# Moving ScalarE's key products, the masked-bias product and a scatter inside a software-pipelined attention loop

**Profile.** How to read it: one execution, slowest core, us unless ns; L and a number is a source line. 1 busy time by engine, 2 the same in 40 slices (tenths; PEclk the granted TensorE clock), 3 DMA queues, 4 the chain that set the end, 5 groups by cost and what they waited for, 6 DMA issues and landing times.

```text
span 564.9 us, 15531 instructions
## 1 busy us (share of the span) xinstructions
PE 488.5 (86%) x4183; PEld 374.8 (66%) x4184; DVE 389.7 (69%) x1384; ACT 365.0 (65%) x793; POOL 360.9 (64%) x606
## 2 busy tenths in 40 slices
PE   2779999977889988889988899886979999999992
PEld 1679999963445554555554555544568999999992
DVE  6868888723568777888777897788776555555540
ACT  1679999976677667776668676675455445554550
POOL 5748778823323477777777777777477765555662
PEclk9999999997699999999999999998899999999996
DMA  9546666700000000000000000000367422222220
GB/s 302 162 125 183 168 182 187 214 1 1 1 1 2 2 11 11 21 21 16 17 14 17 20 19 10 18 16 18 91 178 174 133 82 72 68 63 69 69 62 6
DMA packets 32636, 39.91 MB, mean 71 GB/s; under 512 B 5296, under 2 KB 19250, under 8 KB 32578
## 3 DMA queue, kind: packets, MB, share of 16 engines
q1 hardware_dynamic: 27648, 30.43, 19.7%
q0 software_dynamic: 4256, 8.53, 4.5%
q10 hardware_dynamic: 674, 0.27, 0.2%
HBM read 29.88 MB, written 9.66 MB: 70 GB/s over the span
## 4 chain that ended last, share of the span: by engine, by line
PE 58%; DVE 15%; issue 10%; ACT 7%; POOL 6%; DMA 1%; SPq 0%; POOLq 0%; DVEq 0%; ACTq 0%
PE bank L809 11%; PE bank L797 11%; PE bank L842 8%; PE bank L722 5%; POOL rs L416 4%; PE bank L824 3%; PE bank L914 3%; PE bank L901 3%; DVE mx L1263 3%; PE bank L735 3%; PE bank L870 3%; ACT xs L676 3%; PE bank L859 3%; PE bank L915 3%; DVE xs L1234 2%
## 5 line engine op out<-in xcount | busy, mean ns | idle before, releaser
L842 PE MATMUL bank<-xs,qt 128*64 128x512 f32 x256 | 72.6, 646 | 21.6 <-ACT xs L676 19.9
L534 POOL DMA_INDIRECT out<-eo_b,er_b x53 | 57.0, 1075 | 41.5 <-DVE eo_b L1205 23.5
L436 POOL DMA_INDIRECT rows<-row,pos x64 | 65.5, 1024 | 24.0 <-issue 23.4
L636 ACT ACTIVATE pt<-bank 128x512 f32<-128x512 f32 x64 | 38.0, 593 | 64.0 <-PE bank L870 63.8
L1263 DVE TENSOR_REDUCE mx<-bank 128x8 f32<-128x512 f32 x64 | 44.0, 688 | 50.7 <-PE bank L845 48.8
L809 PE MATMUL bank<-w_sb,xs 128*128 x552 | 73.2, 276 | 0.9 <-DVE xn_area L1205 0.9
L722 PE MATMUL bank<-tok_area 128*128 128x128 f32 x512 | 70.0, 280 | 0.0
L809 PEld LDWEIGHTS bank<-w_sb,xs 128*128 128x128 f32 x552 | 67.2, 192 | 1.5 <-issue 1.3
L722 PEld LDWEIGHTS bank<-tok_area 128*128 128x128 f32 x512 | 64.8, 195 | 1.4
L623 ACT ACTIVATE xs<-bank 128x512 f32<-128x512 f32 x69 | 41.2, 597 | 36.3 <-PE bank L797 36.2
L1010 DVE BATCH_NORM_STATS2 st<-xs 128x6 f32<-128x128 f32 x256 | 55.0, 278 | 13.4 <-POOL nm L418 8.5
(11 more groups left out here) (192 smaller groups left out, 1046.1 us busy)
## 6 DMA issues: line engine op xcount, KB each, us to landing
xs<-in_x SPq DMA_DIRECT2D x64, 256.0 KB, 2.8
tok_out<-in_w SPq DMA_DIRECT2D x16, 256.0 KB, 2.9
er_b<-rows SPq DMA_DIRECT2D x53, 66.0 KB, 1.9
w_sb<-in_w SPq DMA_DIRECT2D x12, 256.0 KB, 5.1
tok_area<-rows SPq DMA_DIRECT2D x16, 66.0 KB, 2.6
rows<-row,pos POOLq DMA_INDIRECT x64, 2.4
out<-eo_b,er_b POOLq DMA_INDIRECT x53, 2.5
rows<-pad SPq DMA_DIRECT2D x12, 66.0 KB
```

What stands on the lines that cost most here:

```text
L436: nc.gpsimd.indirect_dma_start(out=rows[:, :], out_offset=bass.IndirectOffsetOnAxis(ap=pos[:, k, t:t + 1], axis=0), in_=row[:, k, t, 0:ROW ...
L534: nc.gpsimd.indirect_dma_start(out=out, out_offset=bass.IndirectOffsetOnAxis(ap=r[:, TOKEN:TOKEN + 1].bitcast(I32), axis=0), in_=o, in_off ...
L842: mm(sc[s * SEQ:(s + 1) * SEQ, :], qt[:, k, c:c + SEQ], kmix[:, k, :, c:c + SEQ], start=True, stop=False, skip_group_check=True)
```

**Starting point.**

| | us |
|---|---|
| median of three executions | 566.97 (565.29 to 567.43) |
| profiled execution, its own time | 566.85 |
| its span | 564.9 |
| TensorE matmul busy | 488.5 (86%) |
| VectorE busy | 389.7 (69%) |
| ScalarE busy | 365.0 (65%) |
| GpSimd busy | 360.9 (64%) |

**Task.**

```python
q = x @ Wq.T
k = x @ Wk.T
v = (x @ Wv.T).reshape(b, l, h, dh).transpose(0, 2, 1, 3)
scores = jnp.einsum('bld,hd,bsd->bhls', q, mixing, k)
cb = jnp.einsum('bsd,hd->bhs', x, Wb)
scores = (scores + cb[:, :, None, :]) / scale
probs = jax.nn.softmax(scores, axis=-1)
ctx = jnp.einsum('bhls,bhsd->bhld', probs, v)
return ctx.transpose(0, 2, 1, 3).reshape(b, l, d) @ Wd.T + bd
```

**Change tried.** ScalarE's copies of heads 4, 5 and 6 are made at the start of tile 1, right behind the eviction of the keys, ahead of the eviction of the turned exponentials (`pt`) of tile 0; the copy of head 7 moves from tile 3 to the end of tile 2. The eviction of the turned bias (`cbt`) moves ahead of the exponential of tile 2. On GpSimd the product that makes `cbm` moves ahead of the fourth scatter. On TensorE the wait for `cbm` moves from ahead of the first score products to ahead of the bias product that reads it. The number and size of all operations stay the same.

```diff
@@ -478,7 +478,7 @@
                     nc.gpsimd.tensor_tensor(tok_out[:, bass.ds(g * T, T), D:DX], cbf[:, :, H:H + E],
                                             sd2[:, k, :].unsqueeze(2).to_broadcast([P, T, E]), ALU.mult).then_inc(b_g1, 1)
                 if behind:
-                    scatter(u - S6, (par - S6) % 4, (2, 3))
+                    scatter(u - S6, (par - S6) % 4, (2,))
                 if runs(S1):
 
                     g, k = u - S1, (par - S1) % 2
@@ -489,6 +489,8 @@
                         cbt[:, :].rearrange("p (q s) -> p q s", q=2).unsqueeze(2).to_broadcast([CB, 2, H, SEQ]),
                         head_bf[:, :].unsqueeze(1).unsqueeze(3).to_broadcast([CB, 2, H, SEQ]), ALU.mult
                         ).then_inc(b_cbm, 1)
+                if behind:
+                    scatter(u - S6, (par - S6) % 4, (3,))
                 if runs(S4):
                     g, k, kr = u - S4, (par - S4) % 2, (par - S4) % 4
                     v = SMALL3 * g
@@ -628,6 +630,10 @@
 
                 for t in range(T):
 
+                    if t == 1 and runs(S1):
+                        act.wait_ge(b_kt, g1 + 1)
+                        for h in (4, 5, 6):
+                            nc.scalar.activation(kmix[:, k1, h, :], kt[:, k1, :], ACT.Copy, scale=mix_sb[:, h:h + 1])
                     s, tt = (S2, t - 1) if t else (S3, T - 1)
                     if runs(s):
                         n = (u - s) * T + tt
@@ -637,6 +643,10 @@
                                              ACT.Copy).then_inc(b_pt, 1)
                     if t == 2 and runs(0):
                         norm(u, par % 2, (2, 3))
+                    if t == 2 and runs(S1):
+                        need(act, b_cbtr, g1 + 1)
+                        need(act, b_cbm, g1)
+                        nc.scalar.activation(cbt[:, :], bank[2][0:CB, 0:P // 2].bitcast(BF16), ACT.Copy).then_inc(b_cbt, 1)
                     if runs(S2):
                         n = (u - S2) * T + t
                         need(act, b_sub, n + 1)
@@ -662,20 +672,12 @@
                             for odd in range(2):
                                 ins = nc.scalar.activation(v_to(k1, 0, q, odd), v_from(src, q, odd), ACT.Copy)
                         ins.then_inc(b_va, 1)
-                        act.wait_ge(b_kt, g1 + 1)
                     if t == 2 and runs(S5):
                         need(act, c_z, ARGMAX * (g5 + 1))
                         need(act, c_rt, ROUTE * g5)
                         nc.scalar.activation(ze[:, :, :], zx[:, :, :], ACT.Exp).then_inc(c_exp, 1)
                     if t == 2 and runs(S1):
-                        need(act, b_cbtr, g1 + 1)
-                        need(act, b_cbm, g1)
-                        nc.scalar.activation(cbt[:, :], bank[2][0:CB, 0:P // 2].bitcast(BF16), ACT.Copy).then_inc(b_cbt, 1)
-                    if t > 0 and runs(S1):
-                        for h in ((4,), (5, 6), (7,))[t - 1]:
-                            ins = nc.scalar.activation(kmix[:, k1, h, :], kt[:, k1, :], ACT.Copy, scale=mix_sb[:, h:h + 1])
-                        if t == 3:
-                            ins.then_inc(b_kma, 1)
+                        nc.scalar.activation(kmix[:, k1, 7, :], kt[:, k1, :], ACT.Copy, scale=mix_sb[:, 7:8]).then_inc(b_kma, 1)
                     if t == 1 and runs(0):
                         norm(u, par % 2, (0, 1))
                     if t == 3 and runs(0):
@@ -834,13 +836,14 @@
                         if t == 0:
                             need(pe, b_kmv, g + 1)
                             need(pe, b_kma, g + 1)
-                            need(pe, b_cbm, g + 1)
                         need(pe, b_sub, n - 1)
                         sc = bank[4 + t % 2]
                         for s in range(2):
                             c = t * P + s * SEQ
                             mm(sc[s * SEQ:(s + 1) * SEQ, :], qt[:, k, c:c + SEQ], kmix[:, k, :, c:c + SEQ],
                                start=True, stop=False, skip_group_check=True)
+                        if t == 0:
+                            need(pe, b_cbm, g + 1)
                         for s in range(2):
                             ins = mm(sc[s * SEQ:(s + 1) * SEQ, :], of_bf[:, t, :], cbm[:, k, s, :, :], start=False, stop=True,
                                      skip_group_check=True)
```

**Effect.** New time over old: 0.9615, so faster.

| | before | after |
|---|---|---|
| median of four executions | 566.13 us (561.65 to 567.43) | 542.76 us (542.29 to 546.42) |
| span of the profiled execution | 564.9 us | 540.9 us |
| TensorE matmul busy | 488.5 us (86%) | 484.8 us (90%) |
| GpSimd busy | 360.9 us (64%) | 364.0 us (67%) |

The ratio of after to before is 0.9615 (95% interval 0.9546 to 0.9684). The kernel is faster by some 22 us by that ratio, 24.0 us between the two profiled spans.

What follows compares the result with a forecast made beforehand. The prediction took TensorE's stops to bound the 17.13 us iteration, then GpSimd's own work at some 16.1 to 16.5 us. About 0.85 us times 15, or 13 us, off 567 gave 554 us, range 543 to 561 us.

Steps and rivals of the forecast that it cites:

- the mechanism: Before the next group's scores, TensorE's 1.12 us stop for ScalarE's last key product, 19.9 us over 15 times, should go.
- The three key products fit into ScalarE's idle time: On ScalarE ahead of the eviction of tile 0, three moved key products were expected to fit into 2.66 us idle.
- The feared way to a slower kernel: Key products finish after tile 0's turned exponentials are ready; with the fourth scatter earlier, 0.5 us more per iteration, 575 us; slower: 0.05.
- GpSimd takes over as the pace: With TensorE ahead, GpSimd's waits shrink and its own order of work sets the pace at some 16.1 to 16.5 us.
- The forecast's list of GpSimd's waits: GpSimd's waits for others: 0.41 and 0.65 us in the first iteration shown, 0.34 and 0.27 us in the second.
- the sum: Over the loop, about 0.85 us an iteration times 15, or 13 us gained: 567 less 13 is 554 us.
- The forecast price: Gain of about 0.85 us for each of 15 iterations, with GpSimd's own work setting the pace.
- a condition for 20 us or more: If GpSimd has more slack than the rows read show, the gain approaches 20 us or more.
- the limit of 1.9 us an iteration by TensorE alone: By TensorE alone the gain would be up to 1.9 us an iteration, 15 times, some 28 us; not all expected.

**Why the forecast had the side and the mechanism right and the gain at little more than half its size.**

**The main cause.** ScalarE made the last of a group's mixed keys late, and TensorE's next score products stood still for it, 15 times, 19.9 us in all. Moving ScalarE's key products into its idle time is what brings the gain: that move alone took the kernel from 566.57 to 547.58 us, and all the rest of the change without it left the time as it was (ratio 1.0005, 0.9977 to 1.0033). On top of the move, the earlier masked bias has a place, since with the move alone TensorE still stops 9.8 us for it; how much of the time it is worth was not timed to a clear interval (the ratio is 0.9635 with the move alone and 0.9615 with the whole change, and their intervals overlap). In the profiled executions it shows at the start of the loop: the first score products start at 131.05 us with the move alone, at 131.25 us with the rest alone, and at 129.03 us with both.

**The three key products fit into ScalarE's idle time: right.** The copies of heads 4, 5 and 6 take 1.95 us, and ScalarE still waits 0.68 us behind them for the turned exponentials. The feared way to a slower kernel, a late eviction of these and late row coefficients, did not occur: VectorE's waits after the change have none for GpSimd's row coefficients.

**GpSimd takes over as the pace: right in the middle, wrongly put on all groups.** The forecast read GpSimd's remaining waits and gave its own cycle as 16.1 to 16.5 us. Groups 7 to 9 (counted from 0) run at 16.26 us after the change, with TensorE waiting 1.12 us an iteration for GpSimd's split of the bias. With GpSimd's addition of the output bias left out of three tiles of each four, the same groups ran at 15.5 us and the kernel at 538.65 us. From there to group 13 GpSimd starts its split every 16.2 to 16.6 us, while the score products of groups 10 to 13 are 17.25, 15.50, 18.22 and 15.48 us apart. The forecast's list of GpSimd's waits left out one, of 0.28 us ahead of the product that makes the masked bias; with it the first of the two iterations read had 1.34 us of waits and not 1.06 us.

**The step that failed is the sum: 0.85 us times 15, or 13 us.** The profiled spans differ by 24.0 us. The forecast price came from two iterations in the middle of the loop and was laid over all groups; that GpSimd might have more slack elsewhere it named only as a condition for 20 us or more:

- Groups 0 to 6 gained 16.0 us and not 7 times 0.85, or 6.0 us. The first groups issue no scatter, and GpSimd is busy for about 6 us of 15 in groups 1 and 2, so it cannot set the pace. When the scatters begin, it first uses up its slack: its wait ahead of the split was 3.61 us in group 3, 0.80 us in group 4 with the first scatters, and none in groups 5 to 13; TensorE begins to wait for it in group 7. From group 2 on these groups take 15.5 to 15.7 us, where before they took 16.8 to 17.7 us; TensorE is busy for 15.0 to 15.2 us of that and waits 0.34 to 0.48 us for an exponential in each. That is near the limit of 1.9 us an iteration by TensorE alone, which the forecast set aside too early.
- Of those 16.0 us, 4.2 us are TensorE's clock in group 1, which the forecast did not price. Before, TensorE stood still for 1.41 and then 1.17 us just ahead of that group and began it at the lower of its two levels: a tile's score products took 1.97 us, and 1.08 us at full clock. The mean granted clock of the group was 0.78, with 0.50 from 148 to 156 us and 1.00 from 158 us on; after the change it was 1.00 throughout. Of the six kernels profiled, the three with the key products in their old place took 18.5 to 19.9 us for this group, and the three with them moved took 14.4 to 14.5 us. The Trainium skill, "TensorE: Matmul & The Clock Gate", Part 1, lists two states of this clock, 1.2 and 2.4 GHz; the granted clocks of 0.50 and 1.00 agree. The other 11.8 us are 1.7 us a group, twice the forecast price.
- The first score products of the loop started 2.1 us earlier, also not in the sum.
- The rest, groups 7 to 14 and the end, gained 5.9 us and not 8 times 0.85, or 6.8 us. In group 12 the clock after the change dropped to 0.91 in the mean, right after a stop of 1.51 us for GpSimd's split; and a long stop at the end of the loop was not removed but moved. Before, it was 4.23 us ahead of the last group's scores, behind VectorE's work on the routing tables; after, it was 3.08 us ahead of the turning of the last exponentials of the group before, behind the same work and behind three key products of VectorE that took 3.07 us there and not the usual 1.27 us.

The forecast was 554 us with a range of 543 to 561 us; the measured 542.76 us lies just below that edge.

**What to carry to other kernels.**

Busy shares name the next limit only for the stretch that they are read in: a software-pipelined loop has early iterations in which an engine still lacks part of its work, so price them one by one. When a stop of the busiest engine is removed, look at the in-order engine with the fewest waits, counting its transfer issue time; here GpSimd, 67% busy over the whole changed kernel, was busy for 13.24 of 16.26 us in a middle group and had no wait left ahead of its split. Where a stop stands ahead of a stretch with a low granted clock, its price is the stop and the slow stretch behind it. Not every stop has such a stretch: before, a stop of 1.51 us ahead of group 7 left the granted clock at 1.00.

**What the runs showed of the hardware.**

Some of GpSimd's small operations became longer when they fell beside VectorE's key products. In the changed kernel this shows in groups 7 to 9; here is group 8:

```profile
263.81 1.27 DVE L1237 TENSOR_SCALAR xs<-kt,cols 128x512 f32<-128x512 f32 x3
264.00 0.35 POOL L473 CAST cb<-cbr 128x32 bf16<-128x32 f32 x1
264.50 0.28 POOL L475 TENSOR_TENSOR cb<-cbr,cb 128x32 bf16<-128x32 f32 x1
264.75 0.41 POOL L478 TENSOR_TENSOR tok_out<-cbf,sd 128x24 f32 x1
```

Before, in group 7, VectorE's products came later, and the three operations took 0.21, 0.24 and 0.23 us:

```profile
264.31 0.21 POOL L473 CAST cb<-cbr 128x32 bf16<-128x32 f32 x1
264.67 0.24 POOL L475 TENSOR_TENSOR cb<-cbr,cb 128x32 bf16<-128x32 f32 x1
264.87 0.23 POOL L478 TENSOR_TENSOR tok_out<-cbf,sd 128x24 f32 x1
265.69 1.27 DVE L1234 TENSOR_SCALAR xs<-kt,cols 128x512 f32<-128x512 f32 x3
```

In group 8 that is 0.36 us more on the engine that sets the pace there.

The other direction shows once, ahead of the last group's scores in the changed kernel, where GpSimd's product for the masked bias falls beside VectorE's key products:

```profile
363.41 3.07 DVE L1237 TENSOR_SCALAR xs<-kt,cols 128x512 f32<-128x512 f32 x3
363.91 1.89 POOL L487 TENSOR_TENSOR cbm<-cbt,head_bf 96x1024 bf16<-96x1024 bf16 x1 [0.16 <-ACT cbt L649]
```

One of the three key products took 2.18 us; the median of all 64 is 0.48 us. All three kernels that make the masked bias ahead of the fourth scatter have one such product, of 2.17 to 2.18 us; in the three others none takes over 0.75 us.

The Trainium skill, "SBUF — State Buffer", section "Who interferes with whom", says that GpSimd and VectorE share a pair of ports, which the operation that issues first, of either engine, can hold for its whole length. The longer durations agree with that; no run here moved VectorE's products alone, so it is read from the timing and not isolated.
